# Four weighted-value visits per group, and a quarter of the first pass's causal mask moved into spare rows of the score product

### Which function is being tuned?

```python
qkv = x @ Wqkv + bqkv                       # q, k, v: 16 heads of 8 channels
q, k = rope(q), rope(k)
scores = einsum('bhqd,bhkd->bhqk', q, k) * 8 ** -0.5
scores = where(tril(ones(512, 512)), scores, -inf)
out = einsum('bhqk,bhkd->bhqd', softmax(scores), v)
x = layernorm(x + out @ Wproj + bproj)
w, idx = gate(x)                            # 4 of 16 experts per token
y = sum over experts of c * ((silu(x @ w1) * (x @ w3)) @ w2)
x = layernorm(x + y + (silu(x @ ws1) * (x @ ws3)) @ ws2)
```

### Which lines change?

The second part of the weighted values moves from the step of unit 1 to that of unit 0. In the first pass, slot 5 of each channel, zero before, now holds constants: for channel t (t from 0 to 3) of each head, the q side is 1 in the first half of query tile t, and the k side is -3e38 in the second half of key tile t. Their product masks the upper right quarter of each diagonal tile. So the first mask product of a tile covers 64 columns and no longer 128. Only the first group keeps the wide one, since the rows of its pairs are not written by the new transfers. There are four new transfers: two on ScalarE's queue (96 KB each, sequence 0, after the rows of -1) and two on SyncE's queue (128 KB each, sequence 1, inside `set_ones(1)`, ahead of the load of w3). The second pass sees the constants too. The other lines of the diff only write the same tables in another way.

```diff
+BLOCK_SLOT = 5
-WEIGH_AT = {0: (0,), 2: (1, 2), 3: (3,)}
+WEIGH_AT = {0: (0,), 1: (1,), 2: (2,), 3: (3,)}
 CAUSAL_FOR_PART = (3, 4, 4, 5)
...
+        def set_blocks(engine, b, side):
+            pairs = slice(0 if b else 2, PAIRS)
+            engine.dma_start((qs, ks)[side][b][BLOCK_SLOT:P:SLOTS, pairs, :],
+                             block_in[:, side, pairs.start * T // 2:].bitcast(BF16).rearrange("r (p t) -> r p t", t=T)
+                             ).then_inc(ones_loaded[b], 16)
...
                 sp.dma_start(ks[b][MAX_SLOT:P:MAX_STEP, :, :].rearrange("r p t -> r (p t)"),
                              ones_in.bitcast(BF16)).then_inc(ones_loaded[b], 16)
+                for side in range(2):
+                    set_blocks(sp, b, side)
...
                           ones_in.bitcast(BF16)[:, 2 * T:PAIRS * T]).then_inc(ones_loaded[0], 16)
+            for side in range(2):
+                set_blocks(act, 0, side)
...
                 elif n == UNITS:
-                    pe.wait_ge(ones_loaded[0], 16)
+                    pe.wait_ge(ones_loaded[0], 16 * 3)
                 elif n == UNITS * GROUPS:
-                    pe.wait_ge(ones_loaded[1], 16)
+                    pe.wait_ge(ones_loaded[1], 16 * 3)
...
                             rolled = 2 * (half != part)
-                            last = nc.tensor.matmul(slot[:, end - P + HALF * part:end], bits[rows, rolled, :],
-                                                    bits[rows, rolled + 1, HALF * part:P], start=False, stop=(part == 1))
+                            width = P if part == 0 and (b, i) == (0, 0) else HALF
+                            first = HALF * part
+                            last = nc.tensor.matmul(slot[:, end - P + first:end - P + first + width], bits[rows, rolled, :],
+                                                    bits[rows, rolled + 1, first:first + width], start=False, stop=(part == 1))
...
+    blocks = np.zeros((2, SLOTS, 2, PAIRS, TT, 2, HALF), np.float32)
+    for t in range(TT):
+        blocks[:, t, 0, :, t, 0] = 1.0
+        blocks[:, t, 1, :, t, 1] = MASKED
```

More of the change, by code:

```diff
@@ L71, in item_table @@
     for j in range(NQ):
-        at[UNITS * j - 3 if j else -5] = [("m", j)]
+        at[UNITS * j + {6: -3, 7: -3}.get(j, -3) if j else -5] = [("m", j)]
     for k in range(NQ // 2 - 1):
-        at.setdefault(2 * UNITS * k + UNITS + 9, []).append(("ta", k))
-    for step, one in ((26, ("tb", 0)), (28, ("tc", 0)), (33, ("td", 0)), (35, ("te", 0)), (39, ("ct", 0))):
+        at.setdefault(2 * UNITS * k + UNITS + (9, 9, 9)[k], []).append(("ta", k))
+    for step, one in ((26, ('tb', 0)), (28, ('tc', 0)), (33, ('td', 0)), (35, ('te', 0)), (39, ('ct', 0))):
         at.setdefault(step, []).append(one)
@@ L80 @@
 ITEM_AT_STEP = item_table()
-ITEM_BETWEEN = {2: [("ta", 3)], 3: [("tb", 1)], 6: [("te", 1)], 8: [("ct", 1)]}
-ITEM_AFTER = {3: [("tc", 1)], 5: [("td", 1)], 11: [("y1", 1), ("y1", 2), ("y1", 3)]}
+ITEM_BETWEEN = {2: [('ta', 3)], 3: [('tb', 1)], 6: [('te', 1)], 8: [('ct', 1)]}
+ITEM_AFTER = {3: [('tc', 1)], 5: [('td', 1)], 11: [('y1', 1), ('y1', 2), ('y1', 3)]}
 def items_of_chunk(n):
@@ L90 @@
 HIDDEN_AT_STEP = {37: 0, 39: 1}
[L91 to L94, removed]
+WEIGHT_AT = {2: [1], 3: [2], 4: [3], 5: [4, 5], 6: [6], 7: [7], 8: [8], 13: [10], 15: [11], 16: [12], 18: [13, 14, 15, 16, 17]}
+DOWN_AT = {2: [0], 3: [1], 4: [2], 5: [3], 6: [4, 5], 7: [6], 8: [7], 9: [8], 12: [9], 14: [10], 16: [11], 17: [12], 18: [13, 14]}
 TAIL = (15, 16, 17)
@@ L166 @@
 COPY_V_AT = -2
[L167 to L179, removed]
+SIDE_AT_STEP = {28: [('norm1', 0, 0, 2)], 30: [('norm1', 0, 2, 3)], 36: [('start', 0, 0, 4), ('groups', 0, 0, 5)], 37: [('experts', 0, 0, 4)]}
+SIDE_AT_CHUNK = {3: [('norm1', 1, 0, 2)], 4: [('norm1', 1, 2, 3)], 6: [('start', 1, 0, 4), ('groups', 1, 0, 5), ('experts', 1, 0, 4)], 10: [('norm2', 0, 0, 3)], 12: [('norm2', 0, 3, 4)]}
 ROOT_AT_STEP, ROOT_AT_CHUNK = {29: (0, 0)}, {4: (1, 0), 10: (2, 1)}
@@ L198, in layer_kernel @@
 def layer_kernel(nc, xt_in, x, wqk_in, wv_in, small_in, bproj, wproj, w1_in, w3_in, w2_in, cos_in, sin_in, ident_in, bits_in,
-                 ones_in, near_in, chooser_in, out):
+                 ones_in, near_in, chooser_in, block_in, out):
     with ExitStack() as ctx:
@@ L1356, in constants @@
             "in_near": np.concatenate([np.tile(a[FIRST_NEAR:], (2, 1)) for a in (np.cos(freqs)[d // 2], np.sin(freqs)[d // 2] * sign)]),
-            "in_chooser": packed(chooser.reshape(HALF, -1))}
+            "in_chooser": packed(chooser.reshape(HALF, -1)), "in_blocks": packed(blocks.reshape(2 * SLOTS, 2, -1))}
 def laid_out(inputs):
```

### Where does the old version spend its time?

How to read it: one execution, slowest core, us unless ns; L and a number is a source line. 1 busy time by engine, 2 the same in 40 slices (tenths; PEclk the granted TensorE clock), 3 DMA queues, 4 the chain that set the end, 5 groups by cost and what they waited for, 6 DMA issues and landing times.

```text
span 148.7 us, 3206 instructions; the slowest of 8 cores (147.8 to 148.7 us)
## 1 busy us (share of the span) xinstructions
PE 129.9 (87%) x1186; PEld 79.5 (53%) x1186; DVE 97.6 (66%) x205; ACT 80.0 (54%) x155; POOL 80.6 (54%) x132
## 2 busy tenths in 40 slices
PE   7877994789999899989998998999979799997880
PEld 2232632444554455445633442589779587885770
DVE  6189993997888978896991254334757617436652
ACT  0313916599788677768777677633257313451102
POOL 8802847979765649884568533045763410906011
PEclk9999999999999999999999999999999999999998
DMA  4793247310144640000330000267600027970002
GB/s 75 194 336 109 73 135 169 126 53 23 43 133 117 153 111 4 4 4 0 57 110 4 0 4 0 70 182 188 140 0 4 4 74 184 207 177 4 0 0 71
DMA packets 9760, 12.44 MB, mean 84 GB/s; under 512 B 1824, under 2 KB 6368, under 8 KB 9736
## 3 DMA queue, kind: packets, MB, share of 16 engines
q1 hardware_dynamic: 8160, 10.67, 27.5%
q10 hardware_dynamic: 1584, 1.56, 3.8%
HBM read 8.75 MB, written 0.59 MB: 63 GB/s over the span
## 4 chain that ended last, share of the span: by engine, by line
PE 48%; ACT 11%; DVE 11%; issue 7%; POOL 3%; POOLq 1%; DVEq 0%; ACTq 0%
PE psO L984 13%; PE psR L971 8%; ACT probs L743 7%; PE psO L1042 4%; PE psA L797 3%; PE psA L799 3%; PE psA L798 3%; PE psR L803 3%; PE psA L941 3%; PE psA L934 2%; PE psR L1042 2%; PE psR L808 2%; DVE a L439 1%; DVE sh L1299 1%; DVE marked L1258 1%
## 5 line engine op out<-in xcount | busy, mean ns | idle before, releaser
L743 ACT ACTIVATE probs<-psR 128x512 f32<-128x512 f32 x80 | 42.8, 602 | 13.6 <-PE psR L971 13.6
L567 POOL TENSOR_SCALAR_AFFINE_SELECT probs<-probs 128x512 f32<-128x512 f32 (+1 forms) x40 | 21.8, 547 | 18.8 <-ACT probs L743 15.5
L971 PE MATMUL psR<-qs,ks 64*128 64x384 bf16 (+3 forms) x128 | 22.3, 301 | 2.8 <-ACT probs L743 1.7
L1115 DVE TENSOR_REDUCE mx<-psA 128x2 f32<-128x1024 f32 x16 | 19.5, 1221 | 4.5 <-PE psA L941 4.4
L765 ACT ACTIVATE silus<-psA 128x512 f32<-128x512 f32 x18 | 10.7, 598 | 21.5 <-PE psA L799 21.5
L934 PE MATMUL psA<-ks,qs 64*128 64x128 bf16 (+3 forms) x128 | 20.3, 298 | 1.9 <-DVE ks L1103 0.9
L984 PE MATMUL psO<-probs,v 128*18 128x512 f32 (+3 forms) x256 | 21.7, 437 | 0.1
L941 PE MATMUL psA<-bits 64*128 64x128 bf16 (+1 forms) x256 | 18.3, 202 | 0.0
L971 PEld LDWEIGHTS psR<-qs,ks 64*128 64x128 bf16 x128 | 6.8, 94 | 18.1 <-ACT probs L743 10.2
L941 PEld LDWEIGHTS psA<-bits 64*128 64x128 bf16 x256 | 14.0, 94 | 4.1
L1118 DVE TENSOR_REDUCE mx<-psA 128x2 f32<-128x768 f32 x16 | 15.2, 949 | 0.0
(11 more groups left out here) (167 smaller groups left out, 250.0 us busy)
## 6 DMA issues: line engine op xcount, KB each, us to landing
raw<-in_w SPq DMA_DIRECT2D x2, 576.0 KB, 7.5
qs<-parts SPq DMA_DIRECT2D x12, 96.0 KB, 2.2
ks<-bounce_c SPq DMA_DIRECT2D x2, 512.0 KB, 8.8
probs<-bounce_c SPq DMA_DIRECT2D x2, 512.0 KB, 8.8
ks<-parts SPq DMA_DIRECT2D x9, 96.0 KB, 2.2
w2c<-in_w SPq DMA_DIRECT2D x1, 576.0 KB, 5.4
xb<-in_x SPq DMA_DIRECT2D x1, 512.0 KB, 4.3
qs<-bounce_c SPq DMA_DIRECT2D x4, 128.0 KB, 3.2
```

The lines of the kernel that those rows point to most:

```text
L567: nc.gpsimd.affine_select(out=at, in_=at, compare_op=ALU.is_ge, fill=0.0, base=0, pattern=pattern, channel_multiplier=-1).then_inc(causal_ ...
L743: nc.scalar.activation(probs[:, j % 2, 2 * u + half, :], ring_bank("b", 2 * s + half)[:, :], ACT.Exp, scale=SCALE).then_inc(ring_freed_act, 1)
L971: last = nc.tensor.matmul(bank[:, at:at + T - P * kt], ks[b][rows, pair, P * kt:P * kt + P], qs[b][rows, pair, P * kt:T], start=True, stop ...
L1115: last = nc.vector.tensor_reduce(maxima[:, :, u // 2, 3], slot, AX_X, ALU.max)
```

### How long did it take before?

| | before |
|---|---|
| device time, median of 3 | 150.75 us (150.55 to 150.9) |
| the profiled execution | 150.44 us, span 148.7 us |
| TensorE busy | 129.9 us (87%) |
| VectorE busy | 97.6 us (66%) |
| ScalarE busy | 80.0 us (54%) |
| GpSimd busy | 80.6 us (54%) |
| mask products of the first pass (L941) | x256, 18.3 us busy |
| weighted values (L984) | x256, 21.7 us busy |
| chain that ended last | TensorE 48%, ScalarE 11%, VectorE 11% of the span |

### What happened to the run time?

Change in run time: +1.5%.

The changed kernel takes 153.29 us (median of 4 runs), the kernel before 150.82 us in the same comparison; the ratio is 1.0147, with a 95% interval from 1.0102 to 1.0192. Medians are given over all executions, while ratios and intervals leave out those in which the cores of a die ran slower together, as in one of these four (162.17 us; the others 152.53, 152.88 and 153.70 us). The prediction was 149.4 us, in a range of 147.9 to 151.5 us, with a chance of 0.70 for faster.

The account below looks back on a forecast made before the run. Between 36 and 93 us TensorE was taken to set the pace, though not always fed. The terms summed as 150.75 - 2.0 (visit) - 0.8 (mask) + 1.4 (transfers) = 149.4 us, 8 times in 10 between 147.9 and 151.5 us.

Parts of the forecast that it names:

- Filling the wait saves 2.0 us: Second pass, unit 1's step: the moved visit fills TensorE's wait for ScalarE, 0.3 to 0.4 us per group, about 2.0 us saved.
- Seven groups gain, the last is not overlapped in the same way: Second pass: seven groups gain 0.3 to 0.4 us each, less in the first two; the last group is not counted.
- The narrow mask saves 0.8 us: Mask products: 64 columns fewer on 56 of 64 score tiles, at most 1.5 us; weight loads may limit, so 0.8 us.
- The transfers delay the start by 1.4 us: SyncE's queue: two transfers ahead of the w3 load delay it, 1.0 up to 2.3 us, about 1.4 us on the path.
- ScalarE uses w3 without slack: Ahead of the first exponential: ScalarE uses w3 at 29.06 us without slack worth naming, so the 1.4 us delay counts fully.
- The two on ScalarE's queue are free: Opening: the two new transfers on ScalarE's queue fall before its first work and should cost nothing.
- Strongest way to a slower kernel: the w3 load slips by 2.3 us and the moved visit waits for GpSimd or a bank, 152.0 us: w3 load and moved visit: full 2.3 us slip, 1 us or less gained, 152.0 us; chance of slower by over 0.2%: 0.22.

### Why was the prediction wrong?

**The main cause.** The change is slower because it leaves TensorE without work in places that the gains don't touch, and the slowest of eight cores sets the time. One cause is a single visit. Of the eight groups' second parts of the weighted values, the seventh's moves in between the router's logits product and the second-pass scores of the next unit. That holds back the two exponentials that ScalarE takes ahead of the router's own, and the router's chain on ScalarE and VectorE sets the end there: 7.8 us from the logits to the transposes of the router's weights on every core, where it was 6.8 us (7.0 us on two cores). This visit moved alone in the kernel before took 152.87 and 154.68 us where that kernel took 151.5 us, about 1.015; put back alone in the whole change, it took the ratio from 1.0147 to 1.0012. The other cause is the new transfers: alone, with zeros as data and the full mask, 1.0101 (1.0057 to 1.0145). Pairs of kernels that differ in one of the two put the visit at 1.2 to 1.5 per cent and the transfers at 0.6 to 1.0, some of them across chips, so their order is likely and not shown. Both are seen on core 4, one of the two slowest of the profiled execution (150.8 us, 147.8 us before): its first weighted-value product comes 2.95 us late, 1.30 us are won back up to the router's logits, 0.81 us are lost again up to the transposes, and the end is 3.0 us late.

**"Filling the wait saves 2.0 us": the mechanism was right, the size was too large.** The step of unit 1 was indeed starved, and a visit in the step before filled it. The prediction counted 0.3 to 0.4 us for each of seven groups. With the seven other visits moved and nothing else, the kernel is faster, 0.9953 (0.993 to 0.9976), which is 0.7 us of 151.5 us. Four groups took 28.39 us and not 28.98 us, 0.15 us each. Part of the wait seems to have moved on to the next unit: in the changed kernel the two score products at 56.04 us last 0.52 us, where products of this form without a wait take 0.39 us, and 0.79 us in the seventh group, where it was 0.39 us before.

**"Seven groups gain, the last is not overlapped in the same way": the step that failed.** All groups but the last were counted alike, from one that was read between 50 and 59 us. In the seventh, from 84 us, TensorE is not the limit: before, it already waited 0.22 us for the router's weights. The step that failed is to count the seventh group as a gain. On core 2 the visit added 0.77 us up to the router's exponential and 0.29 us in VectorE's chain behind it (its last operation took 0.42 us and not 0.22 us, beside a causal cut of GpSimd), 1.06 us in all, and gave back what the others had won: 0.85 us ahead at the logits product became 0.21 us behind at the transposes.

**"The narrow mask saves 0.8 us": smaller, and nothing in the time.** Four mask products take 0.05 us and not 0.08 us; over four groups 28.56 us and not 29.06 us, 0.5 us. But mask with transfers and transfers alone both measured 1.0101, with intervals of 0.4 to 0.7 per cent to either side, so a gain of 0.5 us (0.3 per cent) isn't excluded. In the first, 5 of 8 cores lost clock near 32 us, in the second 1 of 8. That goes with the wait for the first maxima, which was 0.9 us or more on four of the first and on one of the second; whether the narrow mask has a part in it is not shown.

**"The transfers delay the start by 1.4 us": the mechanism was right, but its largest term was missing.** The prediction had two transfers issued ahead of the load of w3, and the maxima that release the second pass behind that load. So it came: on core 4 the load is issued 1.4 us later (24.19 us, 22.76 us before), takes 5.4 us and not 5.0 us to land, ScalarE waits 0.87 us for it, TensorE waits 1.18 us for the maxima's transfer, and the second pass begins 1.37 us late (29.83 against 28.46 us). Its reading that ScalarE uses w3 without slack was off, though: before, the load had landed 0.7 us ahead of its use there (27.8 against 28.50 us). Where the clock held, the first weighted-value product came only 0.2 us late (36.03 against 35.85 us, core 2, with a wait of 0.34 us). But on six of eight cores the granted clock fell from 2.4 to 1.2 GHz between 28 and 38 us, on core 4 behind a stretch in which TensorE was busy 0.68 us of 2, and there that product came at 38.39 us, 2.95 us late. The forecast had no term for the clock. The price also can't be dodged by moving the transfers on that queue: issued behind the second move of maxima, they let every core keep its clock near 32 us, and came back as a wait of 1.1 to 1.9 us for the maxima of the third group, at 1.0142. The Trainium skill says in "DMA: Bandwidth & Descriptors", section "Issuing engines are not separate DMA queues", that starting transfers from several engines saves only the issuing time, "which is usually small relative to the DMA itself". The trace agrees on the sizes (0.6 us to issue, 2.2 us to land for a move of rows), but here the issues stand in a row without slack, and two of them were 1.2 us of the path.

**"The two on ScalarE's queue are free": right for ScalarE, wrong for the loads beside them.** ScalarE still stood idle for 1.11 us ahead of its first cast on core 4. But these two transfers are issued between 6 and 9 us, while the last loads of the opening are under way. The weights of v, issued ahead of them at about 4 us, landed after 9.4 us on average (8.7 to 10.3) on the 24 cores of the three profiles without the new transfers, and after 10.3 us (8.8 to 11.7) on the 48 cores of the six with them. TensorE waited 0.2 to 0.6 us for them on three of these 48, VectorE 0.3 to 0.5 us for the table of sines on three others, and on none of the 24. Four of those six cores lost clock between 14 and 22 us, of the 66 others four. In the whole change's own profile this cost one core little (148.9 us); with the transfers alone it made the slowest core. No kernel was run without these two alone, so their share in the time is open.

**"Strongest way to a slower kernel: the w3 load slips by 2.3 us and the moved visit waits for GpSimd or a bank, 152.0 us": the place was partly right, the mechanism was not.** The forecast had the load slip by 2.3 us and the moved visits wait, for 152.0 us in all. The load did slip, by 1.8 us on core 4; the moved visit waited for nothing, it made another engine late.

**The clock.** On the two cores that were read closely (4 and 2), the fall follows a time when TensorE was thinly fed: 0.68 us busy of 2 ahead of the one near 32 us, 1.03 us idle in one piece ahead of the one near 95 us. A thin stretch alone doesn't settle it: in the kernel before, core 2 was busy 0.76 us of 2 between 24 and 26 us and kept its clock. The fall near 95 us costs 1.55 us more on a core that has it (18.84 against 17.29 us over the same work). Only the slowest core counts, so a fall on one of eight is enough. The Trainium skill, "TensorE: Matmul & The Clock Gate", section "A second HAM failure mode: psum-queue depth-cycling", tells of a kernel whose short pauses between groups of products make the clock swing between its two levels, at the cost of throughput. These traces agree in part: both levels, 0.50 and 1.00, are there, and the longest pause ahead of these two falls was 1.18 us; but each core falls once at a place and comes back, and does not swing.

**What stays open.** How exactly the loss divides between transfers and visit: the change without the seventh visit was level on one chip and, in two executions on another, at 153.3 and 153.5 us against 151.5 us. Near 32 us the fall goes with TensorE's wait for the first maxima (12 of 13 cores that waited 0.9 us or more had it, over nine profiled kernels, and 7 of the 59 others), but why some cores keep their clock behind the same wait near 95 us (four of eight with that visit alone) was not found. No kernel with the mask's gain and without the issues on SyncE's queue was tried, nor one without the two transfers on ScalarE's.

### What carries over to other kernels?

Before a step is moved in all rounds of a loop, read the rounds that have other work woven in: a move that feeds TensorE in most groups can hold back, in one, the engine on whose chain the rest depends. Count a small transfer by its issuing time on its queue, ask what stands behind it there, and which loads are landing beside it. And where TensorE is thinly fed, price a new wait of a microsecond at the wait plus what half a clock costs afterwards (1.55 us here), on the slowest of all cores.

### What was not expected of the hardware?

- Behind a new wait of about 1 us the clock fell from 2.4 to 1.2 GHz for 3 to 7 us, on some cores and not on others in the same execution (six of eight near 32 us, two of eight near 95 us).
- Two transfers of 96 KB issued behind the loads of the opening went with a later landing of a load issued ahead of them: 10.3 us after its issue on average, and 9.4 us without them.
- A half clock is seen in the count of products, not in the busy time: 9 products against 28 in the same 2 us, both 2.00 us busy.
- VectorE's last router operation took 0.42 us beside a GpSimd operation and 0.22 us without one. This was read from the traces and not isolated.
